# Squares on ScalarE with centred output weights, router logits by token, and an earlier cast of the gate/up weights

**Profile.** The page is one execution under the profiler, slowest core; times in us unless marked ns, Lnnn a source line. Parts: engine busy times, 40 slices in busy tenths (PEclk is TensorE's granted clock), DMA queues, the critical chain, the costliest instruction groups (busy, mean ns, idle before and its releaser), DMA issues.

```text
span 258.7 us, 3802 instructions
## 1 busy us (share of the span) xinstructions
PE 247.7 (96%) x1160; PEld 201.3 (78%) x1160; DVE 172.8 (67%) x355; ACT 127.5 (49%) x252; POOL 128.4 (50%) x115
## 2 busy tenths in 40 slices
PE   6999989999999899999999999999999999999991
PEld 1688878886887687888888888888888888888881
DVE  3867877386699668486566657876566664655646
ACT  3565342725645454494636546553644536455432
POOL 1411331234574656337566574657566575665712
PEclk9999999999999999999999999999999999999998
DMA  7999900066000000000002620110000000000002
GB/s 217 336 428 431 428 36 3 10 171 155 0 4 0 0 0 0 3 0 0 0 0 76 196 67 3 43 41 0 0 0 0 0 0 0 0 0 0 0 3 81
DMA packets 7709, 17.64 MB, mean 68 GB/s; under 512 B 1488, under 2 KB 4688, under 8 KB 6928
## 3 DMA queue, kind: packets, MB, share of 16 engines
q1 hardware_dynamic: 7424, 17.22, 19.2%
q10 hardware_dynamic: 272, 0.26, 0.3%
HBM read 16.29 MB, written 1.18 MB: 68 GB/s over the span
## 4 chain that ended last, share of the span: by engine, by line
PE 76%; DVE 12%; issue 4%; ACT 3%; POOL 2%; DMA 1%; DVEq 0%; POOLq 0%; ACTq 0%
PE psum L415 43%; PE psum L404 29%; DVE glu L1116 2%; DVE stats L947 2%; PE psum L430 2%; DVE x_sb L981 2%; POOL rstd L339 2%; DVE glu L1120 1%; DMA x_sb<-in_x 1%; ACT split L802 1%; PE psum L610 1%; ACT glu L796 1%; ACT guH L765 1%; DVE split L1110 1%; DVE y_sb L1028 1%
## 5 line engine op out<-in xcount | busy, mean ns | idle before, releaser
L344 POOL TENSOR_TENSOR guL<-w_raw,guH 128x512 fp32r<-128x512 f32 x48 | 62.8, 1308 | 89.2 <-ACT guH L765 89.2
L415 PE MATMUL psum<-zH,guH 128*128 128x512 f32 x192 | 75.9, 395 | 0.5 <-POOL guL L344 0.5
L415 PE MATMUL psum<-zH,guL 128*128 128x512 f32 x192 | 74.8, 389 | 0.0
L802 ACT CAST split<-glu 128x512 fp32r<-128x512 f32 x48 | 29.8, 620 | 86.2 <-DVE glu L1120 76.7
L404 PE MATMUL psum<-split 128*128 128x512 f32 x270 | 68.7, 390 | 0.9 <-ACT split L802 0.8
L348 POOL TENSOR_TENSOR split<-w_raw,split 128x256 fp32r<-128x256 f32 x47 | 52.2, 1112 | 15.7 <-ACT split L770 15.7
L404 PEld LDWEIGHTS psum<-split 128*128 128x128 f32 x270 | 50.4, 188 | 12.3 <-issue 1.5
L415 PE MATMUL psum<-zL,guH 128*128 128x512 f32 x192 | 59.2, 389 | 0.0
L1110 DVE TENSOR_TENSOR split<-glu,split 128x512 fp32r<-128x512 f32 x48 | 33.2, 692 | 27.6 <-ACT split L802 27.5
L415 PEld LDWEIGHTS psum<-zH,guH 128*128 128x128 f32 x192 | 36.1, 188 | 9.0 <-issue 1.0
L415 PEld LDWEIGHTS psum<-zL,guH 128*128 128x128 f32 x192 | 36.0, 188 | 7.6
(11 more groups left out here) (106 smaller groups left out, 192.9 us busy)
## 6 DMA issues: line engine op xcount, KB each, us to landing
w_raw<-in_ffn_w SPq DMA_DIRECT2D x6, 1536.0 KB, 16.8
turned<-comb_rows SPq DMA_DIRECT2D x12, 128.0 KB, 3.1
kv<-comb_rows SPq DMA_DIRECT2D x12, 128.0 KB, 3.0
w_att<-in_w_qkvo SPq DMA_DIRECT2D x4, 256.0 KB, 4.7
out<-att SPq DMA_DIRECT2D x8, 128.0 KB, 1.8
x_sb<-in_x SPq DMA_DIRECT2D x3, 256.0 KB, 4.8
turned<-comb_rows SPq DMA_DIRECT2D x8, 64.0 KB, 2.2
kv<-comb_rows SPq DMA_DIRECT2D x8, 64.0 KB, 2.1
```

The source lines that it names most:

```text
L344: nc.gpsimd.tensor_tensor(guL[:, j, :], w_raw[:, c, 0:GU], guH[:, j, :], ALU.subtract).then_inc(guL_ready, 1)
L415: mm = nc.tensor.matmul(dst, a, right[second], start=start and n == 0, stop=stop and n == last)
L802: nc.scalar.copy(gluH[:, j, :], glu[:, j, :]).then_inc(gluH_ready, 1)
```

**Old kernel.**

- runs: 260.78 us median (260.65 to 261.19)
- profiled execution: 260.72 us; span in the trace 258.7 us
- TensorE busy: 247.7 us, 96% of the span, 1160 matmuls
- VectorE, ScalarE, GpSimd busy: 172.8, 127.5, 128.4 us
- chain that ended last: PE 76%, DVE 12%, issue 4%, ACT 3%, POOL 2%
- TensorE busy from 30 to 45 us: 13.87 of 15.00 us
- TensorE busy from 60 to 75, 75 to 90 us: 14.65 and 13.94 of 15.00 us
- TensorE busy in each 15 us from 90 to 240 us: 15.00 us
- mean granted TensorE clock: 0.996 of full speed

**Computes.**

```python
x = L0_attn_x                                   # (2, 512, 256)
x = x + _layernorm(attn(_layernorm(x)))         # K.V state per head, Z = 1/(Q.Ksum + eps), then Wo, bo
x = x + _layernorm(ffn(_layernorm(x)))
# ffn on x (t, 256):
router_logits = x @ gate_w.T                    # (t, 32)
probs = softmax(router_logits); top_w, top_i = top_k(probs, 8); top_w /= top_w.sum()
g = einsum('th,ehi->eti', x, gate_proj)         # INTER = 96
u = einsum('th,ehi->eti', x, up_proj)
o = einsum('eti,eih->eth', silu(g) * u, down_proj)
y = einsum('eth,te->th', o, comb)               # comb: top_w at top_i, 0 elsewhere
```

**Change tried.** Four things change. (1) The norm of batch 0's projection no longer takes its mean and variance from VectorE's statistics: ScalarE subtracts the row means from the output weights and the output bias, so that the projection is centred as it is, and takes sums of squares with its accumulator, of the projection and then of x1. The two centring passes of that norm go; the x1 mean comes from the input's. (2) Tile 2 of batch 1's keys and values is biased by VectorE like the others, not by ScalarE and GpSimd. (3) The router computes logits with tokens on the partitions: 16 products of 64 columns (high and low halves of the gate weights side by side) in place of 4 products of 512 columns, a copy on ScalarE and 4 small products that turned and added the halves; VectorE now adds the halves. (4) In each expert step ScalarE casts the gate/up weights of two steps ahead before it casts the product's high half; in step 8 the expert input of batch 1 moves behind these casts, on VectorE and on ScalarE.

```diff
-        gw = sb("gw", [P, KD, P], F32R)
-        stack = sb("stack", [2 * EXPERTS, EXPERTS])
+        gw = sb("gw", [P, KD, 2 * EXPERTS], F32R)
...
 # TensorE
             def projection(b, tiles=range(TILES)):
-                pe.wait_ge(wo_in, 16)
+                pe.wait_ge(wo_centered, KD)
...
             def route(b):
                 pe.wait_ge(gw_ready, 2)
                 pe.wait_ge(zH_ready, KD * (b + 1))
-                pe.wait_ge(zL_ready, KD * b + (1 if WIDE[b] else KD))
-                for k in range(KD):
-                    product(bank(BANK_LOGITS[b]), gw[:, k, :], zH[:, b, k, :], k == 0, False)
                 pe.wait_ge(zL_ready, KD * (b + 1))
-                for k in range(KD):
-                    mm = product(bank(BANK_LOGITS[b]), gw[:, k, :], zL[:, b, k, :], False, k == KD - 1)
+                for t in range(TILES):
+                    for n, (z, k) in enumerate(itertools.product((zH, zL), range(KD))):
+                        mm = product(bank(BANK_LOGITS[b])[:, 2 * t * EXPERTS:2 * (t + 1) * EXPERTS],
+                                     z[:, b, k, t * P:(t + 1) * P], gw[:, k, :], n == 0, n == 2 * KD - 1)
                 mm.then_inc(logits_psum, 1)
-            def turn_logits(b):
...
 # ScalarE
+            def center_output_weights():
+                act.wait_ge(wo_in, 16)
+                act.wait_ge(bias_in, 16)
+                rows_out = [w_att[:, k, QKV:] for k in range(KD)] + [bias_sb[:, 2 * D_MODEL:]]
+                for n, row in enumerate(rows_out):
+                    nc.scalar.activation(squares[:, n, :], row, ACT.Copy, scale=-1.0 / D_MODEL,
+                                         accum_out=wo_mean[:, n:n + 1]).then_inc(wo_summed, 1)
+                for n, row in enumerate(rows_out):
+                    act.wait_ge(wo_summed, n + 1)
+                    nc.scalar.activation(row, row, ACT.Identity, bias=wo_mean[:, n:n + 1]
+                                         ).then_inc(wo_centered if n < KD else bo_centered, 1)
+            def square_projection():
+                for t in range(TILES):
+                    act.wait_ge(att_biased, t + 1)
+                    nc.scalar.activation(squares[:, t, :], att[:, 0, t, :], ACT.Square, scale=1.0 / 16,
+                                         accum_out=mean_sq[:, 0, t:t + 1]).then_inc(att_squared, 1)
+            def square_x1():
+                act.wait_ge(shift_ready, LN_ATT[0] + 1)
+                for t in range(TILES):
+                    act.wait_ge(att_squared, t + 1)
+                    act.wait_ge(x1_ready, t + 1)
+                    nc.scalar.activation(squares[:, t, :], x1[:, 0, t, :], ACT.Square, scale=1.0 / 16,
+                                         bias=shift[:, LN_ATT[0], t:t + 1],
+                                         accum_out=mean_sq[:, 1, t:t + 1]).then_inc(x1_squared, 1)
-            def logits(b):
...
-            def step(j, s, gu=None, dn=None, between=None):
+            def step(j, s, gu=None, dn=None, between=None, after=None):
                 silu(j, s)
                 if between is not None:
                     between()
-                high_glu(j, s)
                 if gu is not None:
                     split_gu(gu, j, s + 2)
+                high_glu(j, s)
                 if dn is not None:
                     split_dn(dn, 1 - j, s + 1)
+                if after is not None:
+                    after()
...
             split_gu(0, 0, 0)
+            center_output_weights()
             out_turned(qT, 0, 0, oT_psum, oT_ready, WIDE[0])
             keys(1, range(1))
             split_gu(1, 1, 1)
-            center(LN_ATT[0], att[:, 0], rows(att, 0), att_back)
+            square_projection()
             keys(1, range(1, 2))
-            act.wait_ge(kv_psum, TILES + KV_POOL + 1)
-            nc.scalar.copy(kv[:, 1, KV_POOL, :, 0:P],
-                           kv_bank(1, KV_POOL).rearrange("p (m e) -> p m e", e=P)).then_inc(kv_raw, 1)
+            square_x1()
             keys(1, BACK)
...
-            logits(0)
...
+            act.wait_ge(ffn_in[1], 16)
+            split_gu(4, 0, 4)
             split_dn(2, 0, 2)
             high_glu(0, 2)
-            act.wait_ge(ffn_in[1], 16)
-            split_gu(4, 0, 4)
             silu(1, 3)
             split_dn(3, 1, 3)
+            split_gu(5, 1, 5)
             high_glu(1, 3)
-            split_gu(5, 1, 5)
...
+            after = {
                 8: lambda: ln_apply(LN_X1[1], y_sb[:, 1], rows(x1, 1), z_back),
-                12: lambda: logits(1),
...
 # VectorE
+            def input_means():
+                for n, pair in ((0, FRONT), (1, BACK)):
+                    r = slice(pair[0], pair[1] + 1)
+                    m = nc.vector.tensor_scalar(shift[:, LN_ATT[0], r], mv[:, LN_IN[n], r, 0], -1.0 / 16, None, ALU.mult)
+                m.then_inc(shift_ready, 1)
+            def mean_squares(n, which, squared):
+                dve.wait_ge(squared, TILES)
+                nc.vector.tensor_scalar(vareps[:, n, :], mean_sq[:, which, :], LN_EPS, None, ALU.add).then_inc(ln_var, 1)
...
             def choose(b):
-                dve.wait_ge(turned_psum, b + 1)
-                logits = bank(BANK_TURNED_LOGITS[b])[:, 0:TILES * EXPERTS].rearrange("p (t e) -> p t e", t=TILES)
+                dve.wait_ge(logits_psum, b + 1)
+                halves = bank(BANK_LOGITS[b])[:, 0:2 * TILES * EXPERTS].rearrange("p (t h e) -> p h t e", t=TILES, h=2)
+                v = own(nc.vector.tensor_copy(low_logits[:, b], halves[:, 1]))
+                dve.wait_ge(dve_local, v)
+                v = own(nc.vector.tensor_tensor(logits[:, b], halves[:, 0], low_logits[:, b], ALU.add))
...
             keys_values(1, range(1))
-            norm_projection(0, project=True)
-            center_projection(0)
+            input_means()
+            projection(0, range(TILES))
+            mean_squares(LN_ATT[0], 0, att_squared)
             keys_values(1, range(1, 2))
             residual(0, range(TILES))
-            stats_x1(0, range(TILES))
-            variance(LN_X1[0])
+            keys_values(1, range(2, 3))
+            mean_squares(LN_X1[0], 1, x1_squared)
             keys_values(1, range(3, TILES))
             expert_input(0)
...
-                8: lambda: expert_input(1),          # was between: ahead of low_glu
                5: lambda: residual(1, FRONT),
                 6: lambda: stats_x1(1, FRONT),
+                8: lambda: expert_input(1),
```

More of the change, by code:

```diff
@@ L1 @@
+import itertools
 from contextlib import ExitStack
@@ L40 @@
 QKV = 3 * D_MODEL
-KV_POOL = 2
 FRONT, BACK = (0, 1), (2, 3)
@@ L88, in attention_moe_kernel @@
         shift = sb("shift", [P, NORMS, TILES])
+        squares = sb("squares", [P, TILES, D_MODEL])
+        mean_sq = sb("mean_sq", [P, 2, TILES])
+        wo_mean = sb("wo_mean", [P, KD + 1])
         neg_half = sb("neg_half", [P, TILES])
@@ L91, in attention_moe_kernel @@
         zeros = sb("zeros", [P, 512], BF16)
-        gw = sb("gw", [P, KD, P], F32R)
-        stack = sb("stack", [2 * EXPERTS, EXPERTS])
+        gw = sb("gw", [P, KD, 2 * EXPERTS], F32R)
+        low_logits = sb("low_logits", [P, BATCHES, TILES, EXPERTS])
+        logits = sb("logits", [P, BATCHES, TILES, EXPERTS])
         top8 = sb("top8", [P, BATCHES, TILES, TOP_K])
@@ L146, in state_bank @@
             return a_bank(b, 1 + m if b == 0 else m)
-        def logits_T(b):
-            return y_sb[0:2 * EXPERTS, b].rearrange("p t d -> p (t d)")[:, 0:TOKENS]
         BANK_G, BANK_U, BANK_Y = 0, 2, 4
-        BANK_LOGITS, BANK_TURNED_LOGITS = (1, 6), (3, 7)
+        BANK_LOGITS = (3, 7)
         BANK_COMB = 6
@@ L186, in attention_moe_kernel @@
         wo_in = sem("wo_in")
+        wo_summed = sem("wo_summed")
+        wo_centered = sem("wo_centered")
+        bo_centered = sem("bo_centered")
+        att_squared = sem("att_squared")
+        x1_squared = sem("x1_squared")
         mats_in = sem("mats_in")
@@ L193, in attention_moe_kernel @@
         out_done = sem("out_done")
-        gw_zeroed = sem("gw_zeroed")
         gw_ready = sem("gw_ready")
-        stack_ready = sem("stack_ready")
         zeroed = sem("zeroed")
@@ L219, in attention_moe_kernel @@
         kv_biased = sem("kv_biased")
-        kv_biased_pool = sem("kv_biased_pool")
-        kv_raw = sem("kv_raw")
         k_ready = sem("k_ready")
@@ L239, in attention_moe_kernel @@
         logits_psum = sem("logits_psum")
-        logits_ready = sem("logits_ready")
-        turned_psum = sem("turned_psum")
         shifted_ready = sem("shifted_ready")
@@ L331, in _ @@
         def _(pool):
-            nc.gpsimd.memset(gw[:, :, 2 * EXPERTS:].bitcast(F32), 0.0).then_inc(gw_zeroed, 1)
             nc.gpsimd.memset(neg_half[:, :], -0.5).then_inc(setup_pool, 1)
@@ L370, in _ @@
             inverse_root(LN_ATT[0])
[L371 to L374, removed]
             inverse_root(LN_X1[0])
@@ L490, in states @@
             def states(b):
-                pe.wait_ge(kv_biased, TILES + (TILES - 1) * b)
```

(61 more changed lines are left out.)

**Forecast.** TensorE was taken as the bound, never idle from 90 to 240 us, so only its earlier 2.4 us of waits could go: 0.8 + 0.5 + 0.6 = 1.9 us less, 258.9 us, with 8 chances in 10 between 257.8 and 260.5 us.

**After the run.** Run time went down by 1.3%.

The changed kernel takes 257.63 us (median of 4 runs, 257.36 to 257.91) against 260.88 us for the kernel before (4 runs, 260.65 to 261.19): a ratio of 0.987 with a 95% interval of 0.9854 to 0.9885, 3.25 us less. The profiled execution took 257.43 us with a span of 255.4 us.

A forecast was written before the change was run, and what follows sets the result against it.

The forecast's parts named there:

- the 0.6 us before batch 1's state: Attention of batch 1: of TensorE's 1.1 us wait for the last biased keys and values, about 0.6 us goes.
- the 0.0 us for the router: Both routers: new small products cost about what the old wide products and turn did, so nothing enters the sum.
- 1.3 us for the casts: Expert steps: 0.8 us for the product's cast in step 9 and 0.5 us for late low gate/up halves both go.
- TensorE's waits before 90 us: Waits counted as all the change can win: 1.1, 0.8 and 0.5 us, together 2.4 us; TensorE never idle from 90 to 240.
- the list of waits: Profile rows before the change listing TensorE's waits, from which the forecast took 1.1, 0.8 and 0.5 us.
- the 1.1 us before batch 1's state: TensorE's wait for the last biased keys and values of batch 1, of which about 0.6 us was expected to go.
- The router is a draw: Routers, both batches alike: 16 small products, about 2 us, replace four wide ones, about 0.9 us, and a 1.08 us turn.
- 0.8 us for the product's cast in step 9: TensorE's wait for a product cast standing behind batch 1's expert input; all 0.8 us goes, as the cast now comes first.
- 0.5 us for the late low gate/up halves: Two waits of TensorE for halves GpSimd starts late; all 0.5 us goes, its releasing cast no longer waiting for VectorE's product.
- Nothing is lost by the earlier cast: Expert steps: the sum counted no loss from casting gate/up weights before the product's high half.
- The forecast's way to 261.6 us: Strongest opposite case: costlier accumulating passes, late projection, longer chain and doubled small products overrun 2.4 us; slower by over 0.2%: 0.12.
- two delays of 1.5 us: In the 261.6 us case: projection starts 1.5 us late, and the chain behind it to batch 1's state lengthens equally.

**Why the forecast had the direction right and the size too small.**

The main cause of the 3.25 us: VectorE lost the statistics of two norms of batch 0 (of the projection and of x1), so that the last keys and values are biased in time and TensorE no longer waits before batch 1's state (1.27 us in the trace, the largest single part). TensorE's work and restarts around the two routers (0.91 us) and its waits in the expert steps (0.97 us net) went too. Against the kernel before, measured beside it each time, the squares on ScalarE alone took 259.67 against 261.02 us, the squares with VectorE's bias of the third tile 259.88 against 261.10, the router by token alone 260.34 against 261.10 and the earlier casts alone 260.32 against 261.10. The ratios, 0.9948 for the first two parts, 0.9972 and 0.9969, leave 1.1% together; the whole change measured 1.3%, within the intervals.

Two terms of the forecast's sum failed, both too small: the 0.6 us before batch 1's state and the 0.0 us for the router. A third was too large: 1.3 us for the casts.

- **TensorE bounds the kernel and the change can win only TensorE's waits before 90 us.** Right for the casts: from step 16 to step 47, where TensorE is never idle up to 240 us, the changed kernel's lead stays within 0.1 us (3.33 to 3.27 us). Not right for the router: its 0.91 us come from shorter work and fewer restarts, and 0.55 us of them lie behind 100 us, where the list of waits showed nothing. The list that the forecast went by also left out the 2.7 us of waits in the start of the kernel; that cost it nothing, since they gave only 0.09 us.
- **0.6 of the 1.1 us before batch 1's state, since six more ScalarE passes at about 0.5 us would not fit into 2.78 us of idle time and would start the projection late, and since the chain ahead of the last keys and values stays.** This step failed. It summed the durations of single passes, but such passes follow each other at 0.41 us: the six took 2.51 us (20.87 to 23.38 us), accumulator reads included, and the projection's operand was copied no later. The whole wait went: from the projection to the state it is 10.38 us after and 11.65 us before, 1.27 us less, and 1.38 us less by the numerators, two groups of products later. With the squares alone it was 10.38 us as well, with VectorE's bias of the third tile alone 35.88 - 24.56 = 11.32 us. The chain does stay, but without the statistics it is short enough: the last bias starts 10.92 us behind the projection before, 9.22 us after, and 9.45 us with the squares alone.
- **The router is a draw.** This step failed by a little more (0.91 us): it put 2.0 us on either side and gave the router nothing. The two routers gave 0.36 and 0.55 us, and alone the router measured 0.76 us less, a ratio of 0.9972. The old products did take 2.0 us (1.00 and 1.01 us for batch 1), but the 16 small ones took 1.70 to 1.79 us, 0.2 to 0.3 us less than the forecast's pace (8 small turns in 1.04 us) gave. The rest of the gain, 0.1 to 0.2 us in each router, was in no term: the restarts around one more group of products.
- **0.8 us for the product's cast in step 9 and 0.5 us for the late low gate/up halves.** The wait in step 9 and the one at step 8 went, and gave more than their idle time. From the last two gate products of step 9 to those of step 10, an interval which held the 0.80 us of idle time, it is 1.06 us shorter. From the last two up products of step 7 to the last two gate products of step 8, with 0.27 us of idle time, it is 0.74 us shorter (3.46 to 2.72 us), 0.13 us of them from a late start of the down products that the list doesn't show. TensorE's records overlap at full pace (two products are listed with 0.61 us and the next starts 0.46 us after their start) and lengthen around a wait, so idle time in the trace understates what the wait costs. The other half of the 0.5 us, ahead of step 4, gave nothing: a new wait took its place.
- **Nothing is lost by the earlier cast.** This was left out of the sum, and 0.98 us was lost, net of the old wait at step 4. GpSimd, released earlier, now subtracts while VectorE subtracts the product's low half; in steps 2 and 14 that half took 1.75 and 1.48 us in place of 0.69 us, and TensorE waited. With the old order of casts put back in three steps the half took 0.69 us again and the kernel 257.16 us. So the forecast's 1.3 us for the casts was not far above the net (1.95 - 0.98 = 0.97 us; the casts alone measured 0.78 us), by luck: gains and losses were both missed.

The run with the old order in three steps moved two things at once in step 14: GpSimd starts later, and the product's cast comes half a microsecond earlier. That the collision is the part that matters follows from the times: in step 14 the low half, at 0.69 us, would have been done at 113.36 us, and TensorE needed it four products of 0.227 us after 112.79 us, at 113.70 us. In step 2 only GpSimd moved: VectorE's subtraction starts 2.82 us behind the first down product in the changed kernel (60.03 - 57.21) and 2.90 us with the old order (60.17 - 57.27), and yet it took 1.75 us in the one and 0.69 us in the other. At 0.69 us it would have ended at 60.72 us, ahead of the 60.84 us at which TensorE needed it. A run that delays GpSimd alone was not made.

The early cast did not create the collision, it moved it. These are VectorE's groups of low halves before and after:

```profile
L1110 DVE TENSOR_TENSOR split<-glu,split 128x512 fp32r<-128x512 f32 x48 | 33.2, 692 | 27.6 <-ACT split L802 27.5
L1128 DVE TENSOR_TENSOR split<-glu,split 128x512 fp32r<-128x512 f32 x48 | 49.5, 1032 | 28.0 <-ACT split L803 27.9
```

Before, it was VectorE's product of the gate and the router weights, both in SBUF, that mostly ran beside GpSimd: 46 of these took 47.0 us before and 34.9 us after. So VectorE's busy time hardly fell (172.8 to 172.6 us) though it lost the statistics.

The forecast's way to 261.6 us did not come: the passes cost 0.4 us and not far more than 0.5 us, the projection was not late, and the small products took less than forecast. The figure does not follow from its terms either, since two delays of 1.5 us less a gain of 2.4 us are 0.6 us, before any doubled products.

**What to carry to other kernels.**

Price a row of passes by the spacing of their starts, not by the duration of one. Price a change of products by the interval that holds them, restarts included. And price a wait of a pipelined engine by the interval between the same two instructions with and without it, not by the idle time that the profile lists. Before an engine is released earlier, look at what it will run beside: here the freed GpSimd slowed VectorE's low halves, and where the step had slack that cost nothing, but in steps 2 and 14 it cost 0.98 us net. An order that is right for most steps can be kept and the old one left in the few steps without slack.

**What the runs showed of the hardware.**

A VectorE subtraction with both inputs in SBUF, begun while GpSimd's subtraction was under way, ended 0.54 to 0.55 us after GpSimd's did, whether it had begun 0.08 us (60.03 us, GpSimd ending at 61.24) or 0.36 us (112.67 us, GpSimd ending at 113.60) behind it. The same holds through the whole kernel: 34 of the 48 low halves after began while a GpSimd subtraction was under way, and each ended 0.54 to 0.56 us after it; the other 14 took 0.68 to 0.69 us, and all 48 took 0.68 to 0.70 us before, when none began behind one. It looks as if VectorE stood still until GpSimd was done. VectorE's product with one input in PSUM did not mind: 0.691 to 0.693 us in all 46 expert steps from step 2 on, some of them in the middle of a GpSimd subtraction. The Trainium skill says so in "SBUF — State Buffer", sections "SBUF: two separate sides" and "Who interferes with whom": a VectorE instruction with two SBUF inputs and a GpSimd instruction that reads SBUF share a read port, whichever starts first keeps it for the whole instruction, and the other blocks. These rows agree, but for one: a low half that began at 67.72 us, behind a GpSimd root over 128x4 elements (67.60 us, 1.01 us long), took 0.69 us all the same, so that root did not hold VectorE for its whole length.

Two smaller things. An accumulating ScalarE pass over 128x256 without a bias operand costs no more than a plain one: the record of its accumulator read (0.20 us) lies beside the next pass, which starts 0.40 to 0.41 us after the last, and the plain passes behind it start 0.40 us apart too. The x1 squares, which add a bias, started 0.49 to 0.51 us apart (31.12, 31.63, 32.12 and 32.61 us). And fp32r products of 64 columns ran at 0.11 us each, half the time of those of 512 columns (0.227 us), not an eighth.
